# Four graph-attention layers on one core: the round moved ahead of packing on TensorE, shorter lags during the load, narrower slot marks

### What is the reference?

```python
def layer(x, adj, W, a, slope, elu, bias):
    Wh = x @ W                                     # x: 4096 x 64
    e = (Wh @ a[:64])[:, None] + (Wh @ a[64:])[None, :]
    e = leaky_relu(e, slope)                       # 0.2, 0.01, 0.2, 0.01
    att = softmax(where(adj > 0, e, -9e15), axis=1)
    h = att @ Wh                                   # layer 1: + bias, no elu
    return elu(h) if elu else h + bias
for l in range(4):                                 # adj: 4096 x 4096 int32, sparse
    x = layernorm(x + layer(x, adj, ...))
```

### What does the change do?

On TensorE the round of a beat now comes ahead of the packing and the lists. Rounds inside the load (the first 22) use a lag table of their own, in which slope, mask and turned copy come one round earlier. The slot marks of tiles 0 to 7 are made in pieces: only the low part, only the high part, or both, by the chunks in which each can lie, and the matmuls that list the low part are issued only for its chunks. A fourth test joins the overflow flag, and the softmax denominator gets a floor of 1e-30.

```diff
+HIGH_FROM = [SURE[k] + (OFFSET[k] > 0) if SURE[k] else 0 for k in range(PARTED)]
+LOW_TO = [10, 5, 5, 4, 3, 3, 3, 3]
...
+LOAD_LAG = {"spread": 0, "slope": 0, "mask": 1, "exp": 2, "turn": 3, "copy_turned": 3, "aggregate": 4,
+            "combine": 5, "elu": 5, "center": 6, "rstd": 6, "scale": 7}
+LOAD_LAG = {stage: lag + (WAIT_SEGS if stage not in ("spread", "slope", "mask") else 0) for stage, lag in LOAD_LAG.items()}
+ROUND_START = 10
+LOAD_ROUNDS = TILES - ROUND_START
...
+def step_of(l, stage, i):
+    if l == 0 and i < LOAD_ROUNDS:
+        return i - LOAD_LAG[stage] if stage in LOAD_LAG else None
+    p = i - LAG[l][stage]
+    return None if l == 0 and stage in LOAD_LAG and p + LOAD_LAG[stage] < LOAD_ROUNDS else p
...
 def lists(b):
-                            if k0 < PARTED:
-                                at -= PLACE[k0] * P
+                            low = k < PARTED and place < LOW_TO[k]
+                            if low:
                                 less = nbrh[:, b % 2, n * w + k - k0:n * w + k - k0 + 1]
+                                marks = off_row[:, at:at + P] if place < HIGH_FROM[k] else \
+                                    off_low[:, at - PLACE[k0] * P:at - PLACE[k0] * P + P]
                                 nc.tensor.matmul(dst[:, w - 1:w], ones_b[:, :], less, start=False, stop=False)
...
 # TensorE
             for t in range(BEATS):
+                for i in rounds_at(t):
+                    run_round(0, i)
+                    done_rounds = i + 1
                 if t < TILES:
                     pack(t)
...
                     lists(b)
                 if t == SLOPE_BEAT + 1:
                     sum_rows(0)
-                for i in rounds_at(t):
-                    run_round(0, i)
-                    done_rounds = i + 1
...
 # VectorE, slot_rows
                 if k0 < PARTED:
-                    link(mark(sooner, 0, low_start))
-                    link(mark(off_low, 0, low_end, sooner))
-                    link(mark(sooner, 0, start, off_low))
+                    mark(sooner, 0, start, high_alone)
+                    link(mark(sooner, 0, low_start, low_part))
+                    mark(off_row, PLACE[k0] * P, low_over[:, k0:k0 + n], low_alone, sooner)
+                    link(mark(off_low, 0, low_over[:, k0:k0 + n], both_parts, sooner))
+                    link(mark(sooner, 0, start, both_parts, off_low))
+                    mark(off_row, PLACE[k0] * P, end, high_part, sooner).then_inc(slots_made, 1)
                 else:
-                    link(mark(sooner, 0, start))
-                mark(off_row, PLACE[k0] * P, end, sooner).then_inc(slots_made, 1)
+                    link(mark(sooner, 0, start, everywhere))
+                    mark(off_row, PLACE[k0] * P, end, everywhere, sooner).then_inc(slots_made, 1)
```

More of the change, by code:

```diff
@@ L35 @@
 FLOOR = -1e20
+TINY = 1e-30
 BITS = 16
@@ L166, in segs @@
 def segs(l, stage, i):
-    p = i - LAG[l][stage]
-    return STEPS[l][p] if 0 <= p < len(STEPS[l]) else ()
+    p = step_of(l, stage, i)
+    return STEPS[l][p] if p is not None and 0 <= p < len(STEPS[l]) else ()
 def group_of(l, stage, i):
-    p = i - LAG[l][stage]
     if stage in ("turn_x", "copy_x", "project", "copy_wh", "own"):
-        at = p + LAG[l]["turn_x"]
+        at = i - LAG[l][stage] + LAG[l]["turn_x"]
         return GROUP_ORDER[l][TURN_X_AT[l].index(at)] if at in TURN_X_AT[l] else None
+    p = step_of(l, stage, i)
     return GROUP_ORDER[l][GROUP_STEP[l].index(p)] if p in GROUP_STEP[l] else None
@@ L203 @@
 PICK_ORDER = [b for t in range(BEATS) for b in PICK_AT[t]]
-ROUND_START = 10
 OVER_ROUND = 30
@@ L211, in rounds_at @@
     return [t - ROUND_START] if t >= ROUND_START else []
-CONST_WIDTHS = [P, P, P, CODE_W, NCH, MAXR, TILES, 3 * TILES]
+CONST_WIDTHS = [P, P, P, CODE_W, NCH, MAXR, TILES, 4 * TILES]
 def pieces(b):
@@ L246, in gat_kernel @@
             packed[:, sum(CONST_WIDTHS[:i]):sum(CONST_WIDTHS[:i + 1])] for i in range(len(CONST_WIDTHS))]
-        limits = limits_row.rearrange("p (a k) -> p a k", a=3)
+        limits = limits_row.rearrange("p (a k) -> p a k", a=4)
         before = sb("before", [P, P], BF16)
@@ L285, in gat_kernel @@
         low_start = sb("low_start", [P, BMAX], F32)
-        low_end = sb("low_end", [P, BMAX], F32)
         low_less = sb("low_less", [P, BMAX], F32)
@@ L298, in gat_kernel @@
         lonely = sb("lonely", [P, TILES], F32)
-        over = sb("over", [P, 3, TILES], F32)
+        over = sb("over", [P, 4, TILES], F32)
+        low_over = sb("low_over", [P, TILES], F32)
         over_sum = sb("over_sum", [P, 1], F32)
@@ L599, in lists @@
                             nc.tensor.matmul(dst, ones_b[:, :], rows, start=(k == tiles[0]), stop=False)
+                            place = FIRST[k0] + c - FIRST[k]
+                            low = k < PARTED and place < LOW_TO[k]
                             t = nc.tensor.matmul(dst, off_row[:, at:at + P], rows, start=False,
-                                                 stop=(k == tiles[-1] and k0 >= PARTED))
-                            if k0 < PARTED:
-                                at -= PLACE[k0] * P
+                                                 stop=(k == tiles[-1] and not low))
+                            if low:
                                 less = nbrh[:, b % 2, n * w + k - k0:n * w + k - k0 + 1]
+                                marks = off_row[:, at:at + P] if place < HIGH_FROM[k] else \
+                                    off_low[:, at - PLACE[k0] * P:at - PLACE[k0] * P + P]
                                 nc.tensor.matmul(dst[:, w - 1:w], ones_b[:, :], less, start=False, stop=False)
-                                t = nc.tensor.matmul(dst[:, w - 1:w], off_low[:, at:at + P], less,
-                                                     start=False, stop=(k == tiles[-1]))
+                                t = nc.tensor.matmul(dst[:, w - 1:w], marks, less, start=False, stop=(k == tiles[-1]))
                     t.then_inc(list_made, 1)
@@ L910, in _ @@
             nc.vector.memset(half[:, :], -0.5)
+            nc.vector.memset(low_over[:, :], 0.0)
             v.wait_ge(loaded, 16 * NLOAD)
@@ L1006, in slot_rows, with mark @@
                     v.wait_ge(slots_loaded, 32)
-                def mark(dst, place, edges, rest=None):
+                start, end = from_start[:, k0:k0 + n], from_end[:, k0:k0 + n]
+                def mark(dst, place, edges, span, rest=None):
+                    t = None
                     for j in range(n):
-                        w = CHUNKS[k0 + j] * P
+                        c0, c1 = span(k0 + j)
+                        if c0 == c1:
+                            continue
                         at = (PLACE[k0 + j] - PLACE[k0]) * P
-                        out = dst[:, place + at:place + at + w]
+                        here = slice(at + c0 * P, at + c1 * P)
+                        out = dst[:, place + here.start:place + here.stop]
+                        slots = slot_row[:, c0 * P:c1 * P]
@@ L1014, in mark @@
                         if rest is None:
-                            t = nc.vector.tensor_scalar(out, slot_row[:, 0:w], edges[:, j:j + 1], 1.0, ALU.is_lt, ALU.add)
+                            t = nc.vector.tensor_scalar(out, slots, edges[:, j:j + 1], 1.0, ALU.is_lt, ALU.add)
                         else:
-                            t = nc.vector.scalar_tensor_tensor(out=out, in0=slot_row[:, 0:w], scalar=edges[:, j:j + 1],
-                                                               in1=rest[:, at:at + w], op0=ALU.is_lt, op1=ALU.subtract)
@@ L1019, in mark @@
-                    return t
-                start, end = from_start[:, k0:k0 + n], from_end[:, k0:k0 + n]
-                if k0 < PARTED:
-                    link(mark(sooner, 0, low_start))
-                    link(mark(off_low, 0, low_end, sooner))
-                    link(mark(sooner, 0, start, off_low))
-                else:
-                    link(mark(sooner, 0, start))
-                mark(off_row, PLACE[k0] * P, end, sooner).then_inc(slots_made, 1)
+                            t = nc.vector.scalar_tensor_tensor(out=out, in0=slots, scalar=edges[:, j:j + 1],
+                                                               in1=rest[:, here], op0=ALU.is_lt, op1=ALU.subtract)
@@ new lines, in mark, with everywhere, low_part, low_alone @@
+                    return t
+                def everywhere(k):
+                    return 0, CHUNKS[k]
+                def low_part(k):
+                    return 0, LOW_TO[k]
+                def low_alone(k):
+                    return 0, HIGH_FROM[k]
+                def both_parts(k):
+                    return HIGH_FROM[k], LOW_TO[k]
+                def high_part(k):
+                    return HIGH_FROM[k], CHUNKS[k]
+                def high_alone(k):
+                    return LOW_TO[k], CHUNKS[k]
@@ L1064, in mark_slots @@
                 if k0 < PARTED:
```

(9 more changed lines are left out.)

### Where does the old version spend its time?

The page is one execution under the profiler, slowest core; times in us unless marked ns, Lnnn a source line. Parts: engine busy times, 40 slices in busy tenths (PEclk is TensorE's granted clock), DMA queues, the critical chain, the costliest instruction groups (busy, mean ns, idle before and its releaser), DMA issues.

```text
span 617.4 us, 11102 instructions
## 1 busy us (share of the span) xinstructions
PE 380.7 (62%) x3543; PEld 339.4 (55%) x3558; DVE 411.9 (67%) x1867; ACT 364.2 (59%) x797; POOL 328.7 (53%) x344
## 2 busy tenths in 40 slices
PE   2364553638677579850587777338865943886772
PEld 1253442537567568740587676237764833776662
DVE  2798889897988988960227677513676860367686
ACT  3575866856788938830276667217765831765572
POOL 0000177546262252027777776677777777777760
PEclk9999999999977779955699889659999865998796
DMA  7999999997899511001222222222222222222220
GB/s 272 417 393 312 423 359 398 390 340 264 294 313 364 182 19 31 28 25 35 28 29 27 45 36 43 53 26 28 27 45 37 44 55 25 27 39 36 44 43 22
DMA packets 22085, 86.75 MB, mean 141 GB/s; under 512 B 6851, under 2 KB 12102, under 8 KB 17798
## 3 DMA queue, kind: packets, MB, share of 16 engines
q1 hardware_dynamic: 10102, 73.39, 30.5%
q0 software_dynamic: 10880, 11.51, 14.2%
q10 hardware_dynamic: 1040, 1.08, 0.5%
HBM read 80.58 MB, written 5.37 MB: 139 GB/s over the span
## 4 chain that ended last, share of the span: by engine, by line
POOL 32%; issue 12%; DVE 9%; PE 7%; DMA 3%; ACT 2%; POOLq 0%; DVEq 0%; ACTq 0%
POOL xg L490 32%; PE bank L655 2%; DMA xg<-table,index 2%; DVE num L1201 2%; PE bank L535 1%; PE bank L624 1%; DMA table<-wh 1%; DVE stats L1226 1%; DVE lone L1188 1%; PE bank L641 1%; DVE mean_var L1229 1%; DVE arena L1172 0%; DVE res L1223 0%; DVE score L1172 0%; DVE res L1210 0%
## 5 line engine op out<-in xcount | busy, mean ns | idle before, releaser
L490 POOL DMA_INDIRECT xg<-table,index x340 | 328.5, 966 | 270.4 <-DMA table<-wh 110.7
L624 PE MATMUL bank<-packed,xg 128*128 128x128 f32 x744 | 128.2, 314 | 42.9 <-DMA xg<-table,index 41.5
L1172 DVE CUSTOM_DVE_ANT_0 arena<-bank,arena 128x256 f32<-128x256 f32 (+3 forms) x108 | 53.5, 499 | 125.9 <-ACT arena L795 125.8
L783 ACT ACTIVATE arena<-arena,half 128x4096 bf16<-128x4096 int32 x32 | 118.4, 3703 | 22.0 <-DMA arena<-in_adj_t 16.1
L795 ACT ACTIVATE arena<-bank,sloped_own 128x256 f32<-128x256 f32 (+3 forms) x108 | 57.5, 535 | 124.7 <-PE bank L624 124.3
L624 PEld LDWEIGHTS bank<-packed,xg 128*128 128x128 f32 x744 | 121.2, 230 | 2.5
L655 PE MATMUL bank<-xg,arena 128*128 128x64 f32 x558 | 77.9, 278 | 9.5 <-ACT arena L814 8.5
L655 PEld LDWEIGHTS bank<-xg,arena 128*128 128x128 f32 x558 | 73.2, 200 | 13.1 <-ACT arena L814 11.4
L621 PE MATMUL bank<-off_row,wall 128*128 128x256 bf16 (+2 forms) x129 | 43.2, 335 | 58.8 <-DMA xg<-table,index 42.3
L621 PEld LDWEIGHTS bank<-off_row,wall 128*128 128x128 bf16 x144 | 19.0, 132 | 108.9 <-DMA xg<-table,index 92.7
L804 ACT ACTIVATE arena<-arena,neg_max 128x256 f32<-128x256 f32 (+3 forms) x108 | 60.7, 562 | 1.6 <-DVE neg_max L1181 1.6
(11 more groups left out here) (137 smaller groups left out, 657.1 us busy)
## 6 DMA issues: line engine op xcount, KB each, us to landing
arena<-in_adj_t SPq DMA_DIRECT2D x32, 2048.0 KB, 10.6
xg<-table,index POOLq DMA_INDIRECT x340, 2.7
table<-wh SPq DMA_DIRECT2D x24, 132.0 KB, 1.7
table<-wh ACTq DMA_DIRECT2D x1, 1056.0 KB, 19.1
x<-in_x SPq DMA_DIRECT2D x1, 1024.0 KB, 11.2
out_x<-x SPq DMA_DIRECT2D x8, 128.0 KB, 1.9
slot_row<-in_c_slot_row SPq DMA_DIRECT2D x1, 384.0 KB, 11.0
packed<-in_c_packed SPq DMA_DIRECT2D x1, 352.0 KB
```

The source lines that it names most:

```text
L490: pool.indirect_dma_start(out=xg[:, c, :], out_offset=None, in_=table[l][0:rows, :], in_offset=bass.IndirectOffsetOnAxis(ap=index[:, c:c + ...
L624: t = nc.tensor.matmul(bank[:, c * P:(c + 1) * P], tcol_wide(xg[:, c1 + c, TCOL:TCOL + 1]), ident[:, :], start=False, stop=(c == m - 1))
L783: nc.scalar.activation(masks[:, t % 2, :], arena[:, t % 3, :], ACT.Sign, bias=half[:, :]).then_inc(mask_made, 1)
L1172: nc.vector.tensor_tensor_reduce(out=y, in0=score_ps[n % len(score_ps)][:, 0:m * P], in1=y, scale=1.0, scalar=MASKED, op0=ALU.add, op1=ALU ...
```

### How long did it take before?

| what | value |
| --- | --- |
| median of 3 runs | 619.68 us |
| the profiled execution's time, its span | 619.35 us, 617.4 us |
| TensorE matmul busy | 380.7 us (62%) |
| VectorE busy | 411.9 us (67%) |
| ScalarE busy | 364.2 us (59%) |
| GpSimd busy | 328.7 us (53%) |
| adjacency tiles | 32 transfers of 2048 KB, last issued at 201.4 us |
| last mask of a tile starts | 212.68 us |

### What did the forecast say?

VectorE, with least slack, was taken to bound the gain by its 5.8 us of waiting for packing; 3 us from order and lags plus 1 us from marks gave 4 us, 619.7 to 615.5 us, range 608 to 622.

### Did it help?

New time over old: 1.0275, so slower.

The changed kernel takes 637.68 us (median of 10 runs, 633.66 to 648.93) against 618.76 us for the kernel before on the same chips: a ratio of 1.0275, with a 95% interval of 1.0229 to 1.0322. It is slower by about 17 us (0.0275 x 618.76). The ratio compares the fast runs of both kernels with each other, so it differs from the quotient of the medians, which lie 18.9 us apart.

A forecast was written before the change was run, and what follows sets the result against it.

The forecast's parts named there:

- ScalarE mostly finds its input ready: Layer-0 load: with the round and ScalarE's steps earlier, its 4.2, 4.1 and 2.8 us waits for spread, combine, turn mostly go.
- VectorE's 5.8 us of waiting for packing bounds the gain, take back 3: Between 135 and 212 us VectorE waits 5.8 us for packing matmuls; this limits the gain, of which 3 us were counted.
- The way to a slower end: Layer-0 load: packing behind aggregate's wait for combine costs VectorE 3 to 4 us more, ending near 626 us; slower chance 0.12.
- Order and lags were priced as one step: Layer-0 load: the earlier round on TensorE and the shorter lags together were to save 3 us.
- The slot marks were priced at 1 us of gain: Layer-0 load: narrower passes save 5.4 us minus some 2.4 for added instructions, 3 us; most before 130 us, so 1 counts.
- the gain of some 4 us: Whole kernel, gained in the layer-0 load: 4 us less, from 619.7 to 615.5 us.

### Why was the prediction wrong?

The main cause: TensorE starts its matmuls in the order of the program, and the change put the whole round of a beat, with everything it waits for, ahead of the packing that VectorE needs next; with the shorter lags ScalarE, too, needs that round's spread before its next mask. The worst of it is the aggregate, which may not start a new group before VectorE's combine of the same beat has read its bank. The changed kernel takes 637.68 us; with the aggregate alone put back behind packing, and so behind spread, it takes 623.16 us, so 2.1 of the 2.75% lost hang on the place of that one step. Moved in the two waiting rounds alone it takes 630.37 us, so about 9 of the 17 us (4 to 14) are the two waits for combine.

- "ScalarE mostly finds its input ready": this failed. Its waits for spread between 20 and 250 us rose from 21.0 to 49.5 us. Slope has no lag left in the load, so whatever delays the round on TensorE (combine, a gather) delays ScalarE's next mask in the same beat: in beat 20 by a wait of 6.58 us.
- "VectorE's 5.8 us of waiting for packing bounds the gain, take back 3": this step failed, and with it the sign. The bound holds for a wait that is removed. The new order made more of it: 12.8 us became 33.9 us between 20 and 250 us. The prediction had asked what the earlier round gives to its consumers, and not, for every wait inside the round, in which beat its releaser runs.
- The way to a slower end was named rightly: aggregate waits for combine, packing stands behind it, VectorE waits 3 to 4 us more at a combine. The trace shows 4.26 us at beat 20 and 3.59 us at beat 24. It was taken for the less likely case, and put at 626 us, the low end of its own figures (two or three combines at 3 to 4 us give 6 to 12 us, 626 to 632 us), with combine alone in it. Two further delays were left out. One is spread's wait for its first gathers (6.80 and 9.72 us at beats 10 and 14), though beats 10 to 20 as a whole lost only 5.8 us (6.79 - 0.95), since the next beats were shorter. The other comes after beat 30, where ScalarE's last mask lost 5.6 us: the slot sums wait for VectorE there in both kernels (4.25 us before, 6.09 after), but only with the shorter lags does the mask stand behind the round that follows them.
- Order and lags were priced as one step, with one gain. Either one alone is worse than both: the order alone takes 674.79 us, the lags alone 677.61 us. Each alone leaves a producer and its consumer in one beat in the wrong order: spread waits 14 times for masking with the order alone (51.1 us), slope 18 times for spread with the lags alone (47.5 us).
- The slot marks were priced at 1 us of gain. Alone they take 618.21 us, 0.9986 of before (0.9955 to 1.0016): right in that they count for nearly nothing. The reason given, that they fall where the load sets the pace, fits their place in the trace and was not tested by itself.
- That the gain of some 4 us was there to be had is borne out in small part, by one trace: with the aggregate behind packing and the gathers reordered, the mask of beat 30 starts 3.7 us earlier than before, and 2.5 us earlier than with the marks alone. After beat 30 this is lost again, and that kernel ends at 623.65 us.
- A slip without weight: 4 us from 619.7 give 615.7 us, not 615.5.

Open: whether the loss behind the aggregate goes through packing or through spread. Open too is whether the aggregate's own matmuls cost something in the other rounds: between the masks of beats 21 and 24 and of beats 25 and 31 the changed kernel takes 19.34 and 39.81 us, the kernel with the aggregate moved and the gathers reordered 19.15 and 37.90 us, so some 2 us in one trace each. Of the last 4 us of the 623.16 us kernel, reordering the gathers gave back nothing that can be measured; in the trace with both, 1.7 us are lost by the last mask and the rest behind the load.

### What carries over to other kernels?

Before moving a block of work ahead on an engine that works in order, list every wait inside the block and the beat in which its releaser runs: a releaser in the same beat can turn overlap into turn-taking for everything behind it. A shorter lag does the same from the other side: its consumer now waits for all that stands ahead of the producer in that beat. Order and lags of a software pipeline are one decision; here a half of it cost three times what the whole did (some 58 us against 17, by the ratios). When such a change loses time, look for the single step in the block whose releaser still shares its beat, and try moving only that step back; here it gave back about 13 of the 17 us.

### What did the runs show of the hardware?

The write of the 1056 KB table of layer 0 landed after 19.1 us before the change, after 24.6 us in the changed kernel, after 15.0 us with the marks alone and after 36.6 us in one run of the kernel with the aggregate moved in two rounds, though the program up to it is nearly the same and the adjacency transfers run beside it each time. The gathers of the first rounds wait for this write, and with the new order the round, packing and mask stand behind them: at beat 10 TensorE waits 6.80 us for gathers in the changed kernel's trace, 14.96 us in the trace with 36.6 us, and 1.65 us in the trace with the aggregate moved and the gathers reordered, where the write took 19.6 us. So part of the step at beat 10 seems to go with that run's write, by these three traces. The run with 36.6 us took 649.0 us, against a median of 630.37 us for its kernel. The changed kernel's runs spread over 633.66 to 648.93 us, the ones of before over 617.47 to 625.82; whether the write makes this difference is not shown.

The granted TensorE clock from 140 to 180 us fell from 0.98 to 0.70. It is not the cause: with the marks alone it was 0.74 there, and that kernel took 618.21 us; with the order alone it was 1.00, and that one took 674.79 us.
